# First loads by token tiles on SyncE's ring, weights and scales on ScalarE's ring; biases split on three partitions

**Profiler page.** One profiled execution on the slowest core, in us unless ns is written; L12 is line 12 of the kernel. 1 busy time (PEld: TensorE's weight loads), 2 busy tenths in 40 slices (PEclk: granted clock), 3 DMA queues, 4 the chain that ended last, 5 costly groups with the idle time before them and its releaser, 6 DMA issues.

```text
span 373.9 us, 9345 instructions
## 1 busy us (share of the span) xinstructions
PE 341.3 (91%) x3784; PEld 275.7 (74%) x3784; DVE 247.6 (66%) x665; ACT 225.4 (60%) x456; POOL 191.3 (51%) x292
## 2 busy tenths in 40 slices
PE   0696989999999999999999999999999999999993
PEld 0575778777777788777877888777877887877772
DVE  3786498755566777755666786765766786566655
ACT  2887348667887414667888323667878224664570
POOL 4202867797968113787769014887679011412110
PEclk9999699999999999999999999999999999999998
DMA  8976103300100503300100503300100500000003
GB/s 220 373 209 136 43 4 116 114 0 2 34 24 4 166 4 117 112 2 0 45 14 13 159 5 114 114 0 8 45 7 19 153 4 4 0 3 0 0 2 112
DMA packets 20073, 23.36 MB, mean 62 GB/s; under 512 B 1853, under 2 KB 18365, under 8 KB 19902
## 3 DMA queue, kind: packets, MB, share of 16 engines
q1 hardware_dynamic: 19296, 22.03, 19.5%
q10 hardware_dynamic: 734, 0.74, 0.9%
HBM read 14.37 MB, written 4.19 MB: 50 GB/s over the span
## 4 chain that ended last, share of the span: by engine, by line
PE 45%; ACT 20%; DVE 19%; DMA 6%; POOL 5%; issue 2%; SPq 1%; DVEq 0%; ACTq 0%; POOLq 0%
PE bank L852 8%; ACT u_hi L439 6%; DVE u_lo L692 6%; PE bank L908 5%; PE bank L889 5%; DVE st L635 4%; PE bank L873 4%; ACT k_head L451 4%; PE bank L994 4%; DMA q_two<-qT 3%; PE bank L1000 3%; DMA tab<-in_tables 3%; ACT zn L408 3%; ACT bank L439 3%; PE bank L981 3%; PE bank L955 3%
## 5 line engine op out<-in xcount | busy, mean ns | idle before, releaser
L296 POOL TENSOR_TENSOR ve<-mv,eps 128x2 f32<-128x2 f32 x64 | 12.8, 200 | 116.6 <-DVE mv L641 116.3
L408 ACT ACTIVATE zn<-bank,rs 128x256 f32<-128x256 f32 x96 | 40.6, 478 | 31.4 <-POOL rs L298 30.8
L635 DVE BATCH_NORM_STATS2 st<-bank 128x6 f32<-128x256 f32 x96 | 36.3, 420 | 31.6 <-PE bank L963 31.6
L955 PE MATMUL bank<-w,h 128*128 128x256 f32 x192 | 56.5, 380 | 0.0
L692 DVE TENSOR_TENSOR u_lo<-bank,u_hi 128x512 fp32r<-128x512 f32 x48 | 32.6, 686 | 34.8 <-ACT bank L439 34.8
L963 PE MATMUL bank<-w,h 128*128 128x256 f32 x192 | 54.5, 379 | 0.0
L417 ACT ACTIVATE u_exact<-bank 128x256 f32<-128x256 f32 x32 | 12.3, 384 | 65.6 <-PE bank L908 65.6
L664 DVE TENSOR_TENSOR sT<-bank,const 128x512 f32<-128x512 f32 x64 | 43.2, 686 | 13.0 <-PE bank L852 12.7
L298 POOL TENSOR_TENSOR rs<-ve,minus_half 128x2 f32<-128x2 f32 x64 | 45.1, 704 | 5.0
L994 PE MATMUL bank<-u_hi,w_hi 128*128 128x512 f32 x96 | 41.6, 433 | 2.7 <-ACT u_hi L439 2.7
L439 ACT ACTIVATE u_hi<-bank,vec 128x512 fp32r<-128x512 f32 x48 | 34.9, 785 | 10.4 <-PE bank L981 10.3
(11 more groups left out here) (87 smaller groups left out, 674.9 us busy)
## 6 DMA issues: line engine op xcount, KB each, us to landing
x<-in_x SPq DMA_DIRECT2D x8, 512.0 KB, 3.5
ctx<-in_ctx SPq DMA_DIRECT2D x8, 512.0 KB, 4.5
q_two<-qT SPq DMA_DIRECT2D x64, 64.0 KB, 2.0
out<-zn SPq DMA_DIRECT2D x8, 512.0 KB, 3.8
tab<-in_tables SPq DMA_DIRECT2D x4, 512.0 KB, 10.9
q_int<-in_qweights SPq DMA_DIRECT2D x1, 1536.0 KB, 14.8
shared<-in_scales SPq DMA_DIRECT2D x2, 768.0 KB
zn<-in_bias ACTq DMA_DIRECT2D x1, 195.0 KB
```

Of the source, the lines that this page charges most:

```text
L408: act.activation(zn[:, s, 2 * d + i, :], bank[2 * s + d][:, i * D:(i + 1) * D], ACT.Identity, scale=rs[:, s, d, i:i + 1]).then_inc(zn_read ...
L635: dve.bn_stats(st[:, s, d, i, :], src(s, d, i)).then_inc(ln_st, 1)
L955: pe.matmul(out, hT[s][:, 0, t * P:(t + 1) * P], w1[:, blk, 0, :], start=False, stop=False, skip_group_check=True)
```

**Starting point.**

| what | value |
| --- | --- |
| median of 3 runs | 373.82 us (371.96 to 379.0) |
| profiled execution: time, span | 375.79 us, 373.9 us |
| PE, DVE, ACT, POOL busy | 341.3, 247.6, 225.4, 191.3 us |
| DMA rate in the first four slices of 9.35 us | 220, 373, 209, 136 GB/s |
| granted TensorE clock, mean | 0.987 |
| first matmul of linear1 | 65.71 us |

**Computes.**

```python
def retention(Q, K, V):                 # per head, no softmax
    q, k = xpos(split(Q)), xpos(split(K), downscale=True)
    return join(einsum("bhst,bhtd->bhsd", einsum("bhsd,bhtd->bhst", q, k) * decay_mask, split(V)))

def linear(x, q, scale, bias, la, lb):
    w = (q / 7.5 - 1.0) * repeat(scale, 16, axis=1)
    return x @ w.T + bias + (x @ la.T) @ lb.T

def ffn(h):
    for blk in range(3):
        y = linear(h, *layer[2 * blk])
        y = gelu(layernorm(y, gamma[blk], beta[blk]))
        h = linear(y, *layer[2 * blk + 1]) + h
    return h

x = x + tanh(g_xattn) * retention(layernorm(x), ctx, ctx)
x = x + tanh(g_ffn) * ffn(layernorm(x))
```

**Change tried.** On SyncE's ring the first slot's x and ctx are loaded in halves of two tiles, each with its tables; the weights' integers and the scales go to ScalarE's ring, issued after the first and second copy of queries and keys, and the low-rank factors there after the biases. The bias lies on three partitions instead of being broadcast to 65; its three parts are made at the start and nine small DMAs put them into bias_rows. The low-rank sums are copied at units 3 and 4 of the first stage instead of 2 and 5, and the products are issued after units 2 and 3. Weight conversions, the w1 additions and their centring, and GpSimd's w2 work stand at other places; the row mean is scaled by ScalarE instead of VectorE. The scores of the first unit are issued before the last unit's transposes. The diff, cut to its core and with eight spaces of indentation taken off:

```diff
 hT = [sb(f"h{s}", [P, NF, S]) for s in range(SLOTS - 1, -1, -1)][::-1]
 q_int = sb("q_int", [P, LAYERS * NF, D], I32)
-bias_f = zn[0:BIAS_ROWS, 1, 0:BLOCKS, :]
+bias_f = zn[0:BLOCKS, 0, 0, :]
+bias_parts = zn[0:BLOCKS, 0, 2:4, :].rearrange("p t d -> p (t d)").bitcast(BF16).rearrange("p (j d) -> p j d", d=D)
 w_scale = shared[:, 0:NF * LAYERS * D].rearrange("p (k o) -> p k o", k=NF)
 la, lbt = sb("la", [P, 2, D]), sb("lbt", [P, 2, D])
 lora_first = sb("lora_first", [P, 4, NF * D])
 def lora_sum(l):
-    return lora_first[:, l] if l < 4 else qr[:, NF * (l - 4):NF * (l - 3), :].rearrange("p a d -> p (a d)")
+    if l < 4:
+        return lora_first[:, l]
+    return u_exact[:, 0] if l == 4 else zn[:, 1, 2:4, :].rearrange("p t d -> p (t d)")
 bank = [es.enter_context(nc.psum_tensor(f"bank{i}", [P, 512], F32)) for i in range(8)]
 state_bank = bank[6]
...
         tiles, sides = slice(2 * half, 2 * half + 2), slice(2 * side, 2 * side + 2)
         sp.dma_start(tab[:, tiles, sides], tab_d[:, tiles, sides]).then_inc(tab_in[half][side], 16)
-    load_x(0, 0)
-    load_tables(0, 0)
-    load_ctx(0, 0)
-    load_tables(0, 1)
-    for side in range(2):
-        load_tables(1, side)
+    def load_first(dst, src, half, done):
+        tiles = slice(T // 2 * half, T // 2 * (half + 1))
+        sp.dma_start(dst[:, 0, tiles], src[0][:, tiles]).then_inc(done, 16)
+
+    for half in range(2):
+        load_first(x, x_v, half, x_in[0] if half else x_first)
+        load_tables(half, 0)
+        load_first(ctx, ctx_v, half, ctx_in[0] if half else ctx_first)
+        load_tables(half, 1)
     load_x(0, 1)
     load_ctx(0, 1)
-    sp.dma_start(q_int[:, :, :], q_d).then_inc(q_in, 16)
     sp.wait_ge(two_zero, 1)
-    spread_half(0, 0, 0)
-
-    groups = P // GROUP
-    for k in range(NF):
-        sp.dma_start(w_scale[:, k, :],
-                     scale_d[k * groups:(k + 1) * groups].unsqueeze(1).broadcast_to([groups, GROUP, LAYERS * D])
-                     ).then_inc(scale_in[k], 16)
-    spread_half(0, 0, 1)
-    spread_queries(0, 1)
+    spread_queries(0, 0)
+    spread_half(0, 1, 0)
+    sp.wait_ge(rows_zero, 1)
+    sp.wait_ge(bias_rounded, BIAS_PARTS)
+    for j in range(BIAS_PARTS):
+        for b in range(BLOCKS):
+            sp.dma_start(bias_rows[PAIR_W * j:PAIR_W * j + 1, b], bias_parts[b:b + 1, j]).then_inc(bias_set, 16)
+    spread_half(0, 1, 1)
     for p in range(PAIRS - 1):
         pair(p, True)
...
     def pair(p, more):
         for d in range(2):
             inverse_std(p, ln_event(0, 0, d))
+            if p == 0:
+                scale_w2(d)
         if p == 0:
             scale_w2(BLOCKS - 1)
-            for b in range(BLOCKS - 1):
-                w2_less_high(b)
         elif more:
             prepare_k(p + 1, 0, 0)
         inverse_std(p, ln_event(0, 1, 0))
-        if more:
-            prepare_k(p + 1, 0, 0 if p == 0 else 1)
+        if p == 0:
+            w2_less_high(0)
+        elif more:
+            prepare_k(p + 1, 0, 1)
         inverse_std(p, ln_event(0, 1, 1))
+        if p == 0:
+            w2_less_high(1)
         for d in range(2):
             inverse_std(p, ln_event(1, 0, d))
         for d in range(2):
...
                 prepare_q(p + 1, 0, d)
             inverse_std(p, ln_event(1, 1, d))
         if more:
-            for t in range(1 if p == 0 else 2, 3):
+            for t in range(0 if p == 0 else 2, 3):
                 prepare_k(p + 1, 0, t)
             prepare_q(p + 1, 0, 2)
         for blk in range(1, BLOCKS):
...
     def bias_less_row(j):
-        pool.wait_ge(bias_set, j + 2)
-        pool.tensor_tensor(bias_f, bias_f, bias_h[:, :, :], ALU.subtract).then_inc(bias_rest, 1)
-
+        pool.wait_ge(bias_rounded, j + 1)
+        pool.tensor_tensor(bias_f, bias_f, bias_parts[:, j], ALU.add).then_inc(bias_rest, 1)
+
+    pool.memset(eps[:, :], LN_EPS).then_inc(eps_set, 1)
     pool.memset(minus_half[:, :], -0.5).then_inc(half_set, 1)
     pool.memset(ones[:, :], 1.0).then_inc(ones_set, 1)
-    pool.memset(eps[:, :], LN_EPS).then_inc(eps_set, 1)
     pool.memset(q_two[:, :, :, :, :].rearrange("p s f j n -> p (s f j n)"), 0.0).then_inc(two_zero, 1)
+    for j in range(BIAS_PARTS - 1):
+        bias_less_row(j)
     pool.wait_ge(half_set, 1)
     pool.wait_ge(eps_set, 1)
     pool.wait_ge(gate_tanh, 1)
-    for s in range(SLOTS):
-        gate_rows(0, s)
+    gate_rows(0, 0)
+    gate_rows(0, 1)
     for k in range(NF):
         pool.wait_ge(scale_in[k], 16)
     for b in range(BLOCKS):
         scale_weight(2 * b, w1_scaled)
-    for b in range(BLOCKS - 1):
-        bias_less_row(b)
-        scale_w2(b)
     for p in range(PAIRS - 1):
         pair(p, True)
     pair(PAIRS - 1, False)
...
 @block.scalar
 def _(act):
-    act.dma_start(bias_f, bias_d.partition_broadcast(BIAS_ROWS)).then_inc(bias_in, 16)
+    act.dma_start(bias_f, bias_d).then_inc(bias_in, 16)
     act.dma_start(const[:, :], const_d).then_inc(const_in, 16)
-    act.dma_start(la[0:LORA_ROWS * RANK], la_d).then_inc(lora_in, 16)
-    act.dma_start(lbt[0:LORA_ROWS * RANK], lbt_d).then_inc(lora_in, 16)
...
                 if u == T and p >= 1:
                     act.wait_ge(zn_moved, 16 * SLOTS * p)
+                elif u == T:
+                    act.wait_ge(bias_set, 16 * BIAS_PARTS * BLOCKS)
                 normalise_x1(p, 0, u - T)
             if p == 0:
...
                     scale_y1(p, blk + s, 1 - s, 1)
                     if more and e == 0:
                         centre_queries(p + 1, 0, 2)
-                    if p == 0 and e == 0:
+                    if p == 0 and e == 1:
                         centre_w1(BLOCKS - 1)
                     if more and e in (1, 3):
...
                     for j in range(2):
                         evacuate_qk(p + 1, 2 * (e - 1) + j, bank[4 + 2 * s + j])
+                if p == 0 and e == 1:
+                    split_w2(BLOCKS - 1)
         for u in range(T, UNITS) if more else []:
             evacuate_qk(p + 1, u, bank[u % 2])
...
     def bias_part(j):
-        act.activation(bias_h[:, :, :], bias_f, ACT.Copy).then_inc(bias_rounded, 1)
-        act.wait_ge(bias_rounded, j + 1)
-        act.activation(bias_rows[32 * j:32 * j + 1], bias_h[32 * j:32 * j + 1], ACT.Copy).then_inc(bias_set, 1)
-
-    def evacuate_lora(turn):
-
-        for l in range(LORA_ROWS * turn, LORA_ROWS * (turn + 1)):
+        if j:
+            act.wait_ge(bias_rest, j)
+        act.activation(bias_parts[:, j], bias_f, ACT.Copy, scale=-1.0).then_inc(bias_rounded, 1)
+
+    def evacuate_lora(layers):
+
+        for l in layers:
             act.wait_ge(lora_ps, l + 1)
             act.activation(lora_sum(l), bank[l][:, :], ACT.Copy).then_inc(lora_ev, 1)
     def centre_w1(b):
+        act.wait_ge(w1_ready, NF * (b + 1))
+        act.activation(w1_minus_mean[:, b], w1_sum[:, b], ACT.Copy, scale=-1.0 / D).then_inc(w1_mean, 1)
         act.wait_ge(w1_mean, b + 1)
         for k in range(NF):
...
     def prepare_beside_first(u):
-        if u == 0:
-            spread_values(0, 1)
-        if u in (2, 4):
-            act.wait_ge(bias_rest, u // 2)
-            bias_part(u // 2)
-        if u in (3, 5):
-            centre_w1((u - 3) // 2)
-        if u in (4, 5, 6):
-            split_w2(u - 4)
-
-    act.wait_ge(const_in, 16)
-    act.activation(v_pair[:, :, :, :, :, :].rearrange("p s k h a e -> p (s k h a) e"),
-                   const[:, 0:HD].unsqueeze(1).broadcast_to([P, SLOTS * CHUNKS * HEADS, HD]),
+        if u < 2:
+            spread_values(0, 1, range(u, u + 1))
+        if 2 <= u < 2 + BLOCKS:
+            dequantise(2 * u - 3)
+        if u >= UNITS - 2:
+            centre_w1(u - UNITS + 2)
+            split_w2(u - UNITS + 2)
+
+    act.wait_ge(eps_set, 1)
+    act.activation(v_pair[:, 0].rearrange("p k h a e -> p (k h a) e"),
+                   eps[:, 0:1].unsqueeze(1).broadcast_to([P, CHUNKS * HEADS, HD]),
                    ACT.Copy, scale=0.0).then_inc(v_zero, 1)
-    act.wait_ge(bias_centred, BLOCKS)
-    act.wait_ge(bias_set, 1)
+    act.wait_ge(bias_mean, 2)
+    act.activation(bias_f, bias_f, ACT.Identity, bias=bias_mv[0:BLOCKS, 0:1], scale=-1.0).then_inc(bias_centred, 1)
+    act.wait_ge(bias_centred, 1)
     bias_part(0)
     act.wait_ge(gate_in, 16)
     act.activation(tanh_gate[:, :], gate[:, :], ACT.Tanh).then_inc(gate_tanh, 1)
+    for j in range(1, BIAS_PARTS):
+        bias_part(j)
+    act.dma_start(la[0:LORA_ROWS * RANK], la_d).then_inc(lora_in, 16)
+    act.dma_start(lbt[0:LORA_ROWS * RANK], lbt_d).then_inc(lora_in, 16)
     act.activation(table[:, :], gate[:, :], ACT.Gelu)
+    act.wait_ge(const_in, 16)
+    groups = P // GROUP
     for u in range(UNITS):
         evacuate_qk(0, u, bank[6 + u % 2])
+        if u == 0:
+            act.dma_start(q_int[:, :, :], q_d).then_inc(q_in, 16)
         if u == 1:
+            for k in range(NF):
+                act.dma_start(w_scale[:, k, :],
```

(102 more changed lines are left out.)

**After the run.** The edit cost 2.0% of the run time.

The changed kernel took 384.84 us in the median of 4 runs (380.86 to 388.26), the kernel before 373.36 us. The ratio is 1.0197, with a 95% interval of 1.0126 to 1.0269: slower; whether by more than 2% these four runs leave open. Ratios in this text leave out executions more than 1.5% above the fastest of the same kernel, here 388.26 and 386.7 us, so this one differs from the ratio of the two medians. In a second set of runs beside the experiments it was 1.0301 (1.0213 to 1.0388). The profiled execution is the longest of the first four (388.26 us), so its span is read by stretches and not as a whole.

What follows compares the result with a forecast made beforehand. It took the first 66 us to be bound by two transfers on SyncE's ring, then by VectorE. The sum, 7 minus 2 plus 1.5, about 6.5 us less, gave 367.3 us, range 362.0 to 372.5 us.

Steps and rivals of the forecast that it cites:

- 7 and 1.5 us gained: Before the first linear1: third tile's scores 6 to 7 us earlier, the other five tiles 1 or 2 us more.
- given back, some 2 us: Costs: ScalarE issuing large loads and copying low-rank sums, w1 centring before linear1, one more k product on GpSimd; 2 us.
- just ahead of linear1: The new place of the w1 centring, counted within the some 2 us given back.
- one more product of 1.24 us: On GpSimd, on the chain at 89.78 us: one more k product, 1.24 us and an addition, within the 2 us.
- the additions as a gain for the token stage: Fewer VectorE additions in the token stage's first half were to give 1 or 2 us more.
- The first product of keys and tables: Held until 13.15 us by SyncE's fourth load; with 1.5 MB needed instead of 2 MB, put 3 us earlier.
- The five last tiles: Token stage after the third tile: some 3.4 us each, fewer VectorE additions giving 1 or 2 us more.
- From there VectorE is the limit: After the first k product, 17 us of VectorE work; last k product near 28 us instead of 31.56 us.
- The copy of queries into q_two: Held the third tile's scores 12.18 us, to 39.68 us; no longer behind scales, scores near 33 us, 6 to 7 earlier.
- The rival that was named: Scales on ScalarE's ring share engines with the copies, which land late; linear1 waits for w1 and w2 at 65.7 us: 375 us.

**Why the prediction was wrong.**

The forecast was 367.3 us, 6.5 us faster: 7 and 1.5 us gained in the first pair's token stage (from the start to its last scores), 2 us given back. The measured kernel is slower, by 7.4 us by the ratio 1.0197 (11.3 us by the ratio 1.0301 of a second set).

**The main cause is where the weights' work went, and the step that failed first is the term "given back, some 2 us": it measured 10.0 to 11.4 us.** Between the last scores of the first pair and the first scores of the second, the changed kernel took 74.89 us (73.44 us in a second profile) instead of 63.45 us. The engines' busy time there grew by at most 3.7 us (VectorE); the rest is waiting, and TensorE at a granted clock of 0.95 instead of 1.00, as low as 0.71 and 0.57 in the 4 us from 70 and from 102 us, after the waits. Each piece was put into an engine's fixed order ahead of work that the other engines were waiting for:
- ScalarE centres the second block's w1 and rounds its w2 ahead of the normalisation of the pair's second sequence. The factors were there at 67.23 us, the normalisation began at 70.35 us. The forecast had named the centring "just ahead of linear1", but inside its 2 us, without the wait of 1.91 us for VectorE and with nothing standing behind it.
- ScalarE rounds the third block's w2 only behind the copies of two tiles that follow the second linear2; GpSimd waited 5.8 us for it, with the next pair's products and a layer norm behind that. The forecast looked at GpSimd's queue, counted one more product of 1.24 us, and never asked what its first instruction there would wait for.
- VectorE's additions to the third block's w1 are on the chain of waits with 2.25 us at 85.85 us; the forecast had counted the additions as a gain for the token stage that they left, and not where they went.

With only ScalarE's order altered, so that the first two pieces keep nobody waiting, and all loads as in the change, the stretch fell to 66.87 us and the kernel took 0.9989 of the time before (interval 0.995 to 1.0029), against 1.0301 for the changed kernel beside it. In a version with the weights' loads delayed, the same reordering took the ratio from 1.0355 to 1.0171, 6.9 us. So about 7 of the 10 to 11.4 us are ScalarE's order, shown by taking it away. The other 3.4 us (66.87 against 63.45) were not taken away by any run. The chain of waits of the reordered kernel names candidates, the additions on VectorE first, as the stretch from the first to the second linear2 stayed 1.75 us longer than before; after them the third block's centring:
```profile
76.16 2.26 DVE w L807 x4
...
87.20 0.91 ACT w L562 x2
```
Not all of what the median gained by the reordering, 11.6 us, is this cause: by difference some 4 us of it arose in the token stage, which the reordering leaves alone.

**The gain in the token stage was forecast at 7 + 1.5 us and did not come in the changed kernel.** Its last scores came at 60.32 and 64.40 us in two profiles, against 59.12 us before. Step by step:
- The first product of keys and tables was to start 3 us earlier. It did: 10.07 us instead of 13.19 us (the forecast's 13.15).
- The five last tiles were to run at 3.4 us each and give 1 to 2 us. They took 43.72 to 60.32 us, 3.3 us each, 2.8 us less than before.
- "From there VectorE is the limit", with its last product of keys near 28 us, is the second step that failed: it left out the load of ctx. VectorE stood still for 12.5 us, to 31.58 us, for ctx of the pair's second sequence, and the third tile's scores came at 43.72 us instead of the forecast 33 us. ctx had been issued at 6.83 us, last on SyncE's ring. The weights' integers were issued on ScalarE's ring at 12.43 us and landed 10.4 us later, ahead of it. With the weights and scales issued only once ctx had landed, ctx took 12.9 us instead of 24.7 us and VectorE did not wait, so the other ring is what kept it back.
- The copy of queries into q_two, which the scores read, stood on the chain with 12.18 us before and was to be the gain. But TensorE had waited 0.92 us for it; before that it worked on other tiles or waited for their keys. Timeline of the kernel before:
```profile
39.68 2.08 PE L852 MATMUL bank<-q_two,k_head 64*128 64x128 f32 x16 [0.92 <-DMA q_two<-qT]
```
  A shorter copy alone would give no more than that here; the forecast's 7 us needed the first two tiles to be earlier as well.

DMA queues of the changed kernel, 16 to 24 us: packets, MB, share of 16 engines; q10 is ScalarE's ring, q1 SyncE's.
```profile
DMA packets 709, 2.38 MB, mean 297 GB/s; under 512 B 89, under 2 KB 507, under 8 KB 581
...
q10 hardware_dynamic: 234, 1.95, 71.8%
q1 hardware_dynamic: 475, 0.43, 27.4%
```
A packet of q10 is 8.3 KB on average (1.95 MB / 234), one of q1 0.9 KB, and q1 moved 0.43 MB in 8 us, where it had moved 0.72 MB in the 2 us from 12 to 14 us. The forecast had given ctx no term: it took it to be there when VectorE came to it. The Trainium skill, "DMA: Bandwidth & Descriptors", section "Queues, rings and completion order", says that a DMA engine takes turns between its rings by packets and not by bytes; this trace agrees in its direction, with 4.5 times the bytes on the ring of large packets, though that ring moved only half as many packets as the other (234 against 475) and not the same number.

**The rival that was named** was that the scales would share the DMA engines with the copies into q_two, and linear1 wait for its weights: 375 us. It had the right kind of cause in a wrong place: in the changed kernel it was ctx that landed late, and linear1 did not wait for weights; its first matmul came 1.2 us later than before, just as the last scores. The late copies themselves came in two edits. With the weights issued after ctx, ctx was on time and TensorE waited 5.8 us for q_two (part of it from that edit's own wait, which put the copy 3.5 us later than in the reordered kernel). With only the weights' and scales' loads moved to ScalarE's ring in the kernel before, a copy of 15.65 us stood on the chain, the first tile's scores came 3.7 us later and the last ones 0.1 us later, and the ratio was 0.9953 (0.991 to 0.9996). With the scales read as whole rows, at nearly twice the share of the engines, ctx still landed 22.0 us after its issue. The first 42 us carry nearly the same bytes in every version (8.6 to 9.2 MB), and each order of them made another tile the one that waits. So the move to the other ring alone is not what made the kernel slower. That the new loads can gain is seen in the reordered kernel, which has them all: one profiled execution had its last scores at 54.11 us, 5.0 us earlier than before, of the 8.5 us forecast.

**What to carry to other kernels.**

When work leaves one place of an engine's fixed order, price it where it arrives: list what stands behind it on that engine and when each of those was ready, and what its own input waits for; 0.6 us of rounding cost some 4 us here. A second ring does not protect a load: here it carried rows of 6 to 12 KB beside a first ring with rows of 1 KB, and the first ring's last load landed late. An edit that is to test a cause can bring the same fault: a wait put into ScalarE's order to protect one load held up 3.4 us of other work. Where one wait is taken out of a stage that is full of transfers, look for the transfer that lands next before counting the gain.

**What the runs showed of the hardware.**

- The two scale transfers, 8 rows each read 16 times, held ScalarE's ring at some 44% of the 16 engines for over 10 us. Here is the queue table of the changed kernel, 24 to 34 us, and behind it that of the kernel with whole rows, 18 to 26 us.
```profile
q10 hardware_dynamic: 201, 1.19, 44.3%
q1 hardware_dynamic: 357, 0.30, 13.4%
```
```profile
q10 hardware_dynamic: 364, 2.40, 82.7%
q1 hardware_dynamic: 468, 0.40, 18.6%
```
  The Trainium skill, "DMA: Bandwidth & Descriptors", section "Why a DMA increments its semaphore by 16 and not by 1", says that a transfer runs on as many engines, up to 16, as divide the slowest dimension of both sides; worked out from it as an estimate, 8 rows give 8 of 16, half of the engines, and the 44% agree. In the kernel with whole rows the weights' integers were in by 21.5 us, and from 22 to 25 us, with only scales on it, the ring's share was 84.2%.
- A gap on TensorE was followed by a lower granted clock after work had come back. In the kernel with the weights issued after ctx, TensorE did nothing from 34 to 38 us, and the clock was 0.50 from 38 to 46 us, the lower of the two levels (1.2 GHz), and 0.53 in the mean of 38 to 50 us, though TensorE was busy 10.86 of these 12 us. A late transfer thus cost more than its wait.
- VectorE's addition to w1 took 0.43 us at 65.90 us, beside instructions of GpSimd on 2 columns, and 1.48 us beside one on 512 columns, and it ended 0.28 us after that one; at 67.71 us it took 1.03 us and again ended 0.28 us after GpSimd's. Timeline of the changed kernel, 86 us.
```profile
86.36 1.45 POOL L263 TENSOR_TENSOR k_prod<-ctx,tab 128x512 f32<-128x512 f32 x1
...
86.61 1.48 DVE L803 SCALAR_TENSOR_TENSOR w<-u_exact,w 128x256 f32<-128x256 f32 x1
```
  The Trainium skill, "SBUF — State Buffer", section "Terms", says that the two engines share a pair of ports which one of them holds for a whole instruction while the other is blocked; these two rows are in keeping with it, but no run tested it.
